# Last mixture-of-experts stage: every expert on every token, or 15 tiles of expert-sorted token slots

## What was changed

Only the last stage changes, with small tables for it made earlier on GpSimd and VectorE while the cross attention of layer 1 runs. The (token, expert) pairs that were chosen, 1024 of them, are placed in slots sorted by expert, each expert's region padded to a multiple of 128; 15 tiles of 128 slots always suffice, and 15 are always processed. The ranks come from products of 0/1 matrices on PE. Per tile, GpSimd gathers the 128 normalized rows from a copy in DRAM, SyncE reads the tile's expert number into a register and loads that expert's weights (640 + 64 inner columns, four buffers), the up projection takes the gathered tokens as the stationary operand and all 704 gate and 704 up columns as moving ones, in three passes over split operands. The down projection is one pass of plain float32. The scaled rows are added by an indirect DMA into a DRAM copy of `x`, and the output is copied from there.

```diff
-L1F = (68, 44, 512, 256)
+FULL, PART1 = 5, 64
+INTER = FULL * P + PART1
+TILES, SLOTS, RAWS, GATHERS = 15, 16, 4, 4
...
+        def tiles_sync(sp):
+            def whole(r, first):
+                sp.dma_start(tw[:, r, :, :], w_l1f[bass.ds(first, FULL)].rearrange("k p m -> p k m")).then_inc(tile_loaded[r], 16)
+            def part_of(r, chunk, row):
+                sp.dma_start(tw_part[:, r, :, :], w_l1f[bass.ds(chunk, 1)].rearrange("a p (g i) -> p (a g) i", i=P)[:, 0:4, bass.ds(row, PART1)]).then_inc(tile_loaded[r], 16)
+                sp.dma_start(td_part[:, r, :], w_l1f[bass.ds(chunk, 1), bass.ds(row, PART1), 4 * P:6 * P].rearrange("a p m -> p (a m)")).then_inc(tile_loaded[r], 16)
...
+            sp.wait_ge(mo["expert"], mo_at("expert", 1))
+            for m in range(1, TILES):
+                r = m % RAWS
+                e = sp.value_load(expert_of[0:1, m:m + 1], min_val=0, max_val=E1 - 1)
+                if m >= RAWS:
+                    sp.wait_ge(mo["low_a"], mo_at("low_a", m - RAWS + 1))
+                    sp.wait_ge(mo["low_b"], mo_at("low_b", m - RAWS + 1))
+                    sp.wait_ge(mo["down"], mo_at("down", m - RAWS + 1))
...
+                whole(r, first)
+                part_of(r, pair * CH1 + FULL, odd * PART1)
+            sp.wait_ge(added, 16 * TILES)
+            sp.dma_start(out, sums_d[0:NTOK].rearrange("(t p) d -> p t d", p=P)).then_inc(stored, 16)
...
         def l1f_pe(pe):
-            for k in range(CHUNKS):
-                ffn_up(pe, NF + k, CH0 + k, k % 2, None if k else 5)
...
-                if k:
-                    down(k - 1)
-            down(CHUNKS - 1)
...
+                mm3(ps[:, b, :], o, columns(0, 0, 512), c == 0, c == 1)
+                mm3(ps[:, b + 1, 0:2 * TAIL].rearrange("p (g i) -> p g i", g=2), o, tails, c == 0, c == 1)
+                last = mm3(ps[:, b + 2, :], o, columns(1, 0, 512), c == 0, c == 1)
...
+                for k in range(FULL + 1):
+                    last = nc.tensor.transpose(turned_in_bank()[:, k * P:(k + 1) * P], hx[:, u, k * P:(k + 1) * P], ident[:])
...
+                for k in range(FULL):
+                    nc.tensor.matmul(ps[:, 7, 2 * P:4 * P], hxt[:, u, k * P:(k + 1) * P], tw[:, r, k, 4 * P:6 * P], start=k == 0, stop=False)
...
+            for m in range(TILES + 1):
+                if m < TILES:
+                    up(m, 0)
+                if m:
+                    turn_h(m - 1)
+                if m < TILES:
+                    up(m, 1)
+                if m + 1 < TILES:
+                    gathered(m + 1)
+                if m:
+                    down(m - 1)
...
         def l1f_pool(pool):
...
+                nc.gpsimd.indirect_dma_start(xg[:, r, :], None, xn_d[:, :], bass.IndirectOffsetOnAxis(gather_idx[:, m:m + 1], 0)).then_inc(gather_landed[r], 16)
...
+                nc.gpsimd.indirect_dma_start(sums_d[:, :], bass.IndirectOffsetOnAxis(scatter_idx[:, m:m + 1], 0), og[:, m % 2, :], None, compute_op=ALU.add).then_inc(added, 16)
...
+            for m in range(TILES + 2):
+                if m >= 2:
+                    scatter(m - 2)
+                if m + 1 < TILES:
+                    low_b(m + 1)
+                if m + 3 < TILES:
+                    gather(m + 3)
...
         def l1f_act(act):
...
+            for m in range(TILES + 1):
+                if m + 1 < TILES:
+                    high_b(m + 1)
+                if m:
+                    h_copy(m - 1)
+                if m + 1 < TILES:
+                    high_a(m + 1)
+                    x_high(m + 1)
+                if m < TILES:
+                    gate_of(m)
...
         def l1f_dve(dve):
...
+            for m in range(TILES + 2):
+                if m >= 2:
+                    scaled(m - 2)
+                if m + 1 < TILES:
+                    low_a(m + 1)
+                    x_low(m + 1)
+                if m < TILES:
+                    product(m)
```

More of the change, by code:

```diff
@@ L14 @@
 I16 = mybir.dt.int16
+I32 = mybir.dt.int32
+U32 = mybir.dt.uint32
 P = 128
@@ L103, in build @@
         gate_lo = sb("gate_lo", [P, 2, C2, 8], F32R)
+        mw = ExitStack()
+        xg = sb("xg", [P, GATHERS, D], ctx=mw)
+        xgt_hi = sb("xgt_hi", [P, 2, C2, P], F32R, mw)
+        xgt_lo = sb("xgt_lo", [P, 2, C2, P], F32R, mw)
+        act_g = sb("act_g", [P, 2, INTER], ctx=mw)
+        hx = sb("hx", [P, 2, (FULL + 1) * P], ctx=mw)
+        hxt = sb("hxt", [P, 2, (FULL + 1) * P], ctx=mw)
+        og = sb("og", [P, 2, D], ctx=mw)
+        place_j = sb("place_j", [P, 8, P], F32R, mw)
+        mw.close()
         raw = sb("raw", [P, 2, 1024])
@@ L109, in build @@
         ctx = sb("ctx", [P, NKT, D])
+        below = sb("below", [P, P], BF16)
+        ones_bf = sb("ones_bf", [P, P], BF16)
+        before = sb("before", [P, NT, 8], BF16)
+        count_j = sb("count_j", [P, P], I32)
+        token1 = sb("token1", [P, 2, NT], I32)
+        idx_p = sb("idx_p", [P, 2], I32)
+        per_p = sb("per_p", [P, 4])
         soft = sb("soft", [P, 3, 512])
@@ L148, in build, with mo_at @@
         l0 = {n: sem("l0_" + n) for n in ("lam", "q", "v", "qe", "ke", "ve", "s", "se", "dve", "sh", "e", "d", "t", "te", "pv", "ohi", "olo")}
-        ff = {n: sem("ff_" + n) for n in ("lg", "dve", "shift", "e", "comb", "ghi", "glo", "g", "sg", "h", "hhi", "hlo", "ev")}
-        l1 = {n: sem("l1_" + n) for n in ("set", "sqq", "kst", "qst", "sqk", "acck", "accq", "accp", "ms", "var", "diag", "placed", "s", "se", "dve", "sh", "e", "p", "t", "te", "u", "uhi", "ulo", "ohi", "olo")}
-        la = {n: sem("la_" + n) for n in ("wl", "tab", "kd", "km", "lt", "lte", "dve", "krot", "q", "qm", "qe", "s", "sh", "e", "p", "t", "te", "pv", "ohi", "olo")}
+        ff = {n: sem("ff_" + n) for n in ("lg", "dve", "shift", "e", "comb", "gates", "g", "sg", "h", "hhi", "hlo", "ev")}
+        l1 = {n: sem("l1_" + n) for n in ("set", "sqq", "kst", "qst", "sqk", "acck", "accq", "accp", "ms", "var", "placed", "s", "se", "dve", "sh", "e", "p", "t", "te", "u", "uhi", "ulo", "ohi", "olo")}
+        la = {n: sem("la_" + n) for n in ("wl", "tab", "kd", "km", "lt", "lte", "dve", "q", "qm", "qe", "s", "sh", "e", "p", "t", "te", "pv", "ohi", "olo")}
+        again = {
+            "logits": ("wx_hi", 3), "chosen": ("filled", 2), "counts": ("mm", 5), "over": ("ke", 2), "ranks": ("ve", 2), "token_v": ("dve", 13), "place": ("q2", 1),
+            "tokens": ("vr", 2), "weight_v": ("vq", 2), "weights": ("qrep", 3), "dve": ("kint", 2), "shift": ("kd", 2), "tanh": ("k1", 2), "expert": ("kres", 2),
+            "gather_at": ("k2", 2), "scatter_at": ("krep", 2), "x_t": ("idbf", 3), "x_hi": ("vti", 4), "x_lo": ("vi_t", 2), "hi_a": ("vi", 2), "hi_b": ("pta", 2),
+            "low_a": ("turn", 16), "low_b": ("qkt", 16), "up": ("s", 64), "gate": ("nm", 64), "h": ("nb", 64), "h_t": ("e", 64), "ht": ("pt", 62),
+            "down": ("pv", 64), "scaled": ("rs", 8), "zeroed": ("y", 1), "count": ("at_t", 2), "table": ("at_hi", 2)}
+        mo = {n: x0[first] for n, (first, _) in again.items()}
+        tile_loaded, TURNED = turned_in, 16 * H * NT // RING
+        gather_landed = [sem("gather_landed_%d" % r) for r in range(GATHERS)]
+        added = sem("added")
+        sums_set, xn_stored, WV = wv_hi, wv_lo, H // VG
+        def mo_at(name, n):
+            return again[name][1] + n
         x_ready = sem("x_ready")
@@ L172, in build @@
         SET_UP = 6
[L173 removed]
+        NA = L1A[0]
         def token_halves(pe, n):
@@ L230, in load_latent @@
             load_part(sp, "a", 3)
-            for j in range(L1A[1] + 2):
-                if 1 <= j and j + 1 < L1A[1] + 2:
+            for j in range(L1A[1]):
+                if 1 <= j and j + 1 < L1A[1]:
                     load_part(sp, "b", j + 1)
-                if j + 4 < L1A[1] + 2:
+                if j + 4 < L1A[1]:
                     load_part(sp, "a", j + 4)
@@ L510, in build @@
         mc.close()
+        m5 = ExitStack()
+        tw_part = sb("tw_part", [P, RAWS, 4, PART1], ctx=m5)
+        td_part = sb("td_part", [PART1, RAWS, 2 * P], ctx=m5)
+        logit = sb("logit", [P, NT, 16], ctx=m5)
+        best = sb("best", [P, NT, 8], ctx=m5)
+        marked = sb("marked", [P, NT, 16], ctx=m5)
+        chosen = sb("chosen", [P, NT, 8], BF16, m5)
+        chosen4 = sb("chosen4", [P, NT, 8, 4], BF16, m5)
+        shift = sb("shift", [P, NT, 8], ctx=m5)
+        over = sb("over", [32, P], BF16, m5)
+        slot1 = sb("slot1", [P, NT, 8], ctx=m5)
+        own = sb("own", [P, 3, NT], ctx=m5)
+        own_i = sb("own_i", [P, 2 * NT], I32, m5)
+        own_tile = sb("own_tile", [P, 2 * NT], I32, m5)
+        own_row = sb("own_row", [P, 2 * NT], I32, m5)
+        in_tile = sb("in_tile", [P, 2 * NT, SLOTS], ctx=m5)
+        token_v = sb("token_v", [P, 2 * NT, SLOTS], F32R, m5)
+        tile_at = sb("tile_at", [1, SLOTS], ctx=m5)
+        begun = sb("begun", [1, SLOTS, 8], ctx=m5)
+        begun_sum = sb("begun_sum", [1, SLOTS], ctx=m5)
```

(191 more changed lines are left out.)

235 lines of the change are left out of this document (172 added, 63 removed).

## The program it belongs to

```python
x = hidden_states.reshape(-1, HIDDEN)            # 512 tokens x 256
router_logits = x @ Wg.T                         # 8 experts
probs = jax.nn.softmax(router_logits, axis=-1)
topk_vals, topk_idx = jax.lax.top_k(probs, TOP_K)              # TOP_K = 2
topk_vals = topk_vals / jnp.sum(topk_vals, axis=-1, keepdims=True)
combine = jnp.zeros((T, NUM_EXPERTS), dtype=x.dtype)
combine = combine.at[jnp.arange(T)[:, None], topk_idx].add(topk_vals)
out = jnp.zeros_like(x)
for e in range(NUM_EXPERTS):
    h = jax.nn.silu(x @ w1[e].T) * (x @ w3[e].T)               # 704 wide
    out = out + combine[:, e:e + 1] * (h @ w2[e].T)
...
x = x + _L1_ffn_ref(_layernorm(x, axis=-1), L1_ffn_Wg, L1_ffn_w1, L1_ffn_w3, L1_ffn_w2)
```

## The kernel as it stood

| what | before |
|---|---|
| median time of 3 runs | 862.57 us (856.88 to 863.19) |
| span of the profiled execution (its own time is not listed apart) | 861.1 us |
| PE busy, share of the span | 796.4 us, 92% |
| DVE / ACT / POOL busy | 586.7 / 454.5 / 362.0 us |
| chain that ended last: PE, DVE, POOL | 60%, 15%, 10% |
| HBM read | 46.05 MB |
| last stage's weights, 44 x (256 + 128) KB | 16.9 MB |

### One profiled run, no edit

How to read it: one execution, slowest core, us unless ns; L and a number is a source line. 1 busy time by engine, 2 the same in 40 slices (tenths; PEclk the granted TensorE clock), 3 DMA queues, 4 the chain that set the end, 5 groups by cost and what they waited for, 6 DMA issues and landing times.

```text
span 861.1 us, 16433 instructions
## 1 busy us (share of the span) xinstructions
PE 796.4 (92%) x6011; PEld 628.3 (73%) x6011; DVE 586.7 (68%) x881; ACT 454.5 (53%) x979; POOL 362.0 (42%) x401
## 2 busy tenths in 40 slices
PE   7889998799999899899979999988998999999997
PEld 6523335688888678687658998767886788888886
DVE  5998994788878577798865655467874555554543
ACT  2878886344544345345456666334562545454543
POOL 2188886332422344347802223213341444454542
PEclk8955555999999999999989999998999999999999
DMA  5189996121211232111201111101110333333331
GB/s 179 37 154 160 176 177 121 49 62 49 70 56 35 70 89 83 49 37 57 67 7 37 32 49 44 62 25 51 50 38 26 92 90 95 92 92 92 92 92 49
DMA packets 107066, 64.35 MB, mean 75 GB/s; under 512 B 71921, under 2 KB 94961, under 8 KB 106994
## 3 DMA queue, kind: packets, MB, share of 16 engines
q1 hardware_dynamic: 106994, 63.37, 30.1%
HBM read 46.05 MB, written 0.52 MB: 54 GB/s over the span
## 4 chain that ended last, share of the span: by engine, by line
PE 60%; DVE 15%; POOL 10%; issue 6%; ACT 5%; DMA 2%; SPq 1%; DVEq 0%; POOLq 0%; ACTq 0%
PE ps L159 16%; PE ps L160 14%; PE ps L161 14%; POOL pt L780 6%; PE ps L1642 4%; DVE x L1409 2%; PE ps L2003 2%; PE ps L1112 2%; DVE qrot L2175 2%; PE ps L1622 2%; POOL nb L787 1%; PE ps L1123 1%; ACT h_hi L1391 1%; DVE hh L1399 1%; ACT soft L2136 1%
## 5 line engine op out<-in xcount | busy, mean ns | idle before, releaser
L294 POOL TENSOR_TENSOR wa_lo<-raw,wa_hi 128x512 fp32r<-128x512 f32 (+1 forms) x120 | 146.8, 1226 | 202.3 <-ACT wa_hi L283 202.0
L294 POOL TENSOR_TENSOR wb_lo<-raw,wb_hi 128x256 fp32r<-128x256 f32 (+1 forms) x112 | 95.7, 857 | 210.0 <-ACT wb_hi L283 210.0
L159 PE MATMUL ps<-xt_hi,wa_hi 128*128 128x512 f32 (+1 forms) x348 | 138.9, 399 | 0.9 <-DVE soft L1267 0.9
L160 PE MATMUL ps<-xt_lo,wa_hi 128*128 128x512 f32 (+1 forms) x348 | 134.5, 386 | 0.0
L161 PE MATMUL ps<-xt_hi,wa_lo 128*128 128x512 f32 (+1 forms) x348 | 134.3, 386 | 0.0
L1403 DVE TENSOR_TENSOR h_lo<-hh,h_hi 128x512 fp32r<-128x512 f32 x56 | 60.0, 1072 | 46.8 <-ACT h_hi L1391 46.8
L283 ACT ACTIVATE wa_hi<-raw 128x512 fp32r<-128x512 f32 (+1 forms) x120 | 64.5, 545 | 50.0 <-PE ps L161 26.2
L883 ACT ACTIVATE kres<-ps,nb,qs 128x1024 int16<-128x1024 f32 x64 | 77.0, 1204 | 17.5 <-POOL nb L787 15.9
L1399 DVE TENSOR_TENSOR hh<-sg,ps 128x512 f32<-128x512 f32 x56 | 38.5, 687 | 67.7 <-PE ps L161 63.3
L1016 DVE TENSOR_REDUCE nm<-ps 128x1 f32<-128x1024 f32 x64 | 77.9, 1222 | 9.5 <-PE ps L706 6.9
L159 PEld LDWEIGHTS ps<-xt_hi,wa_hi 128*128 128x128 f32 x348 | 66.7, 192 | 13.6 <-issue 2.2
(11 more groups left out here) (313 smaller groups left out, 1841.5 us busy)
## 6 DMA issues: line engine op xcount, KB each, us to landing
raw<-w_l1f SPq DMA_DIRECT2D x44, 256.0 KB, 2.7
raw<-w_l1f SPq DMA_DIRECT2D x44, 128.0 KB, 2.0
raw<-w_l0a SPq DMA_DIRECT2D x16, 256.0 KB, 2.8
raw<-w_l1p SPq DMA_DIRECT2D x32, 128.0 KB, 2.1
raw<-w_l1x SPq DMA_DIRECT2D x32, 128.0 KB, 2.2
raw<-w_l1a SPq DMA_DIRECT2D x16, 256.0 KB, 2.6
raw<-w_l0f SPq DMA_DIRECT2D x12, 256.0 KB, 2.7
raw<-w_l0a SPq DMA_DIRECT2D x16, 128.0 KB, 2.1
```

The source lines that it names most:

```text
L159: nc.tensor.matmul(o, a[0], b[0], start=start, stop=False, **kw)
L160: nc.tensor.matmul(o, a[0], b[1], start=False, stop=False, **kw)
L294: last = nc.gpsimd.tensor_tensor(split_lo, src, split_hi.bitcast(F32), ALU.subtract)
```

## Forecast, written ahead of the run

The prediction took an 8.7 us engine loop per tile as the bound: first up projection near 683, fourteen periods to 805, last up projection 809, 12 to 14 us more to about 822, uneven DMA to 825 us; range 803 to 858.

## Timing with the edit

Change in run time: -2.9%.

The changed kernel takes 838.81 us (median of 4 runs, 835.51 to 840.02) against 862.88 us for the kernel before (median of 4). The ratio is 0.971 with a 95% interval of 0.966 to 0.976: faster by 2.9%. The profiled execution of it is the shortest of the four, 835.51 us, with a span of 833.7 us.

The account below looks back on a forecast made before the run.

Parts of the forecast that it names:

- PE needs 6.3 us a tile: Last stage, PE: up projection about 3.8 us plus transposes and float32 down projection 2.5, 95 us for 15 tiles.
- PE no longer sets the pace, a loop of about 8.7 us does: Last stage, per tile: copy, splitting, Silu, product, transposes and hand-overs through the engines take about 8.7 us, above PE's 6.3.
- GpSimd's share: Last stage, GpSimd per tile: 3.5 us of splitting and two indirect transfers, coming near the 8.7 us loop.
- VectorE's low part takes 2 to 3 us: Leg of the tile loop: VectorE's low_a takes 2 to 3 us, by 1.07 us per 512.
- 2.2 MB of weights take 7.8 us: Last stage, DMA: weights grow to 2.2 MB a tile, taking 7.8 us at 277 GB/s.
- Routing is exposed, 22 us, first up projection near 683: Before the first tile: ranks, slots, row copy and first gather take 22 us after the norm's last transposes begin at 660.65.
- 12 to 14 us behind the last up projection: End of kernel: last tile's Silu to scatter and output copy take some 12 to 14 us after 809, to about 822.
- Gaps could halve PE's clock: Last stage, strongest way to end slower: PE alone needs 12.6 us a tile, end near 875 us; any slower outcome 0.10.
- uneven transfers: Allowance for uneven DMA, raising the forecast from about 822 to 825 us.

## Looking back

### Why the prediction held, and where its steps did not

The main cause of the faster time is the work taken from PE. Before, the last stage was PE's: PE was busy 188 of 190 us, and with a third of its passes in that stage left out the old kernel became 32.8 us faster. 44 chunks at 4.31 us became 15 tiles at 8.89 us; from the first to the last Silu that is 64.6 us less. Of it 36.4 us were given back, 28.0 in the routing ahead of the first tile and 8.4 behind the last.

- **"PE needs 6.3 us a tile": too low.** With GpSimd's subtraction and most weight loads left out, PE had no gap and a tile took 7.7 us. The mis-sized term is the float32 down projection. A row of 128 columns at 0.13 us had been read as a whole product, but a float32 product shows as two instructions: five products of 256 columns are 10 of them and take 2.16 us at full clock, 0.43 each, not 0.26. With the sixth, over the part chunk, that is 2.8 us where 1.6 had been reckoned, most of the 1.4 that were missing. That agrees with the Trainium skill, FP8 and Floating Point Precision, section TensorE Precision Notes, by which true FP32 takes four passes: 0.43 us for 256 columns is nearly four times what an fp32r pass needs, 0.23 us for 512. PE did not set the distance between tiles, so this cost only the end.
- **"PE no longer sets the pace, a loop of about 8.7 us does": right in size by luck, 8.89 us, and wrong in its legs.** With a third of the up projection's passes left out the distance stayed at 8.86 us. But the loop that had been forecast (turned h copied, high part, VectorE's low part, low part of the gathered rows, Silu, product, transposes) was the shorter one: without GpSimd's subtraction, and with the work of all its own legs in place, several tiles followed at 7.6 to 7.7 us. The one that sets the pace goes through GpSimd. From one Silu (721.19) to the next (729.83) it runs Silu and product until 722.93, scaling of the tile before and hand-over until 723.60, scatter until 725.20, GpSimd's larger subtraction until 727.62, VectorE's behind it until 729.3, low part of the gathered rows until 729.8: 8.64 us. GpSimd's share had been put at 3.5 us of splitting; its two subtractions took 2.9 and 2.2 us on the mean. Without them the distance fell to 8.07 us and the stage by 11.0 us; with only the scatter moved behind them, to 8.52 us and by 4.2 us. The sum itself was loose as well: by the rows it named, the high part would be 1.9 us and not the 1.5 that was put (it took 1.48), and the low part 3.2 and not 2 to 3; most of its other legs stood in no row.
- **"VectorE's low part takes 2 to 3 us": right, 2.85 us, and it is the neighbour that makes it so.** Without GpSimd's subtraction it took 1.8 us. In the steady part GpSimd was done with its scatter at 725.20 and both engines were through with the subtractions at 729.92: 4.7 us, where the three take 2.34, 0.74 and 1.75 us by themselves, 4.83 in all. They run one after the other, not together. Which goes first decides the distance: where GpSimd's smaller piece also comes ahead of VectorE's, VectorE's takes 3.3 us and the distance is 9.2 us (four of the five tiles with that distance), and where it comes behind, 2.7 to 2.8 and 8.63 to 8.75 us. By the Trainium skill, SBUF — State Buffer, section Who interferes with whom, a VectorE instruction with two SBUF inputs contends with a GpSimd instruction that reads SBUF; this trace agrees, with 2.85 us beside GpSimd against 1.75 alone.
- **"2.2 MB of weights take 7.8 us": near enough.** The limit was met at 8.07 us, at 0.95 of the DMA engines' time, once the subtractions were gone. In the changed kernel itself it cost nothing: with the traffic cut by more than half the time stayed (837.63 us).
- **"Routing is exposed, 22 us, first up projection near 683": right.** It began at 685.3, 22.3 us after the last transposes of the norm (663.0). The 2.3 us came before: the stage began 0.8 us later, and the norm's second half took 3.15 us beside GpSimd's split of the first tile, where two such instructions had taken 1.68. What was left out is the second tile, for whose rows the first Silu waits. Its weights can be asked for only when the experts are known (675.7); they landed at 688.3, and the second up projection followed 9.2 us behind the first, about as much as a period had been put at. Part of these 22.3 us is the program's own: PE makes 28 bf16 products in the routing whose results nothing reads. Eight of them ran until 670.84, 1 us after VectorE had the choice of experts ready (669.84), and eight more held the first tile's gathered rows from 680.5 until 683.6. What they cost or bring in all, no run tried.
- **"12 to 14 us behind the last up projection": too short, 18.7 us.** The last tile's transposes stand behind the down projection of the tile before and its scaling, and so begin 3.4 us after its Silu, where Silu and product alone take 1.8; and the last down projection ran with a granted clock of 0.64 in that stretch, its ten instructions 4.1 us where they took 2.3.
- **"Gaps could halve PE's clock": it did not happen where it counts.** Between 700 and 820 us the granted clock was 1.00, the full 2.4 GHz. It was lower in the routing (0.68 to 0.84) and at the end (0.64), and it fell to 0.91 in the middle when PE's passes were cut in the changed kernel. The half clock of the kernel before, 0.50 from 40 to 140 us, came with PE busy 92 of 100 us there, so that stretch does not show that gaps bring it.

The forecast was 825 us and the measured 838.8: the longer end made nearly 6 us of it, the tiles (8.89 for 8.7, a last up projection of 5.1 for 4) nearly 4, the late start 2, less the 3 us that had been allowed for uneven transfers; and the profiled execution, by which these are counted, is 3 us quicker than the median, with 2 us between span and time.

These rows of the changed kernel, in order of time, show the two subtractions that hold each other up, and the loop behind them; from 733.34 on, a tile where both of GpSimd's pieces go ahead of VectorE's:

```profile
723.60 1.60 POOL L2501 DMA_INDIRECT sums_d<-og,scatter_idx  x1 [2.03 <-DVE og L2685]
...
724.66 2.96 POOL L2478 TENSOR_TENSOR up_lo<-tw,up_hi 128x1024 fp32r<-128x1024 f32 x1
...
726.58 2.78 DVE L2478 TENSOR_TENSOR up_lo<-tw,up_hi 128x1536 fp32r<-128x1536 f32 x1 [3.25 <-ACT up_hi L2521]
727.02 2.90 POOL L2487 TENSOR_TENSOR up_lo<-tw_part,up_hi 128x256 fp32r<-128x256 f32 x1
729.28 0.47 DVE L2670 TENSOR_TENSOR xgt_lo<-ps,xgt_hi 128x128 fp32r<-128x128 f32 x2
729.83 0.76 ACT L2547 ACTIVATE act_g<-ps 128x704 f32<-128x704 f32 x1 [2.90 <-issue]
...
731.49 0.48 DVE L2685 TENSOR_SCALAR og<-ps,slot_w 128x256 f32<-128x256 f32 x1
...
733.34 2.93 POOL L2478 TENSOR_TENSOR up_lo<-tw,up_hi 128x1024 fp32r<-128x1024 f32 x1
...
735.25 3.31 DVE L2478 TENSOR_TENSOR up_lo<-tw,up_hi 128x1536 fp32r<-128x1536 f32 x1 [3.28 <-ACT up_hi L2521]
735.69 1.25 POOL L2487 TENSOR_TENSOR up_lo<-tw_part,up_hi 128x256 fp32r<-128x256 f32 x1
```

GpSimd's piece of 256 elements takes 2.90 us at 727.02, of which 2.3 lie behind the end of its own subtraction before (727.62). The same piece takes 0.74 us where VectorE reads nothing beside it (698.73 us), so over half of it is waiting for VectorE, though the profile counts it all as busy.

### What to carry to other kernels

When a change takes work from the engine that sets the pace, size the next limit by walking every queue in its program order, with what stands in it between two uses (here a scatter ahead of a subtraction); the busy shares do not show it. Splitting elementwise work between VectorE and GpSimd bought little or nothing here, where both read two operands from SBUF: what each takes alone added up to 4.8 us. VectorE alone would need some 3.2 us for all of it, an estimate from its 1.75 us for 1536 of the 2816 elements that no run tried. A routed stage pays for its routing before the first tile and for the way out of the last, some 36 us more than before here, which is to be set against what the tiles save.

### What was not expected of the hardware

- A GpSimd subtraction of 256 elements per partition took 0.74 us alone and up to 2.90 us beside VectorE's, and VectorE's of 1536 elements 1.75 and up to 3.3 us.
- With fewer passes PE was granted less clock in the middle of the stage, 0.91 for 1.00.
- The last packets of the first gather, issued at 676.1, ended at 680.5, 4.4 us later; the two issued behind it, beside the weight loads, took 6.8 and 8.4 us to land. The adding scatter took 3.66 us from issue to landing at the end.
